# A decoder layer: two x tiles per batch loaded by ScalarE's queue, feed-forward rows turned by DMA, other lengths in retention's plan

**Profiler page.** One profiled execution on the slowest core, in us unless ns is written; L12 is line 12 of the kernel. 1 busy time (PEld: TensorE's weight loads), 2 busy tenths in 40 slices (PEclk: granted clock), 3 DMA queues, 4 the chain that ended last, 5 costly groups with the idle time before them and its releaser, 6 DMA issues. The chain is left out here.

```text
span 1773.8 us, 36662 instructions
## 1 busy us (share of the span) xinstructions
PE 1639.9 (92%) x13158; PEld 729.5 (41%) x13158; DVE 1321.0 (74%) x2954; ACT 1054.4 (59%) x1861; POOL 1079.0 (61%) x1020
## 2 busy tenths in 40 slices
PE   5999999989999999999897889999999996899997
PEld 2433344433434334343233444454454543444443
DVE  6778656777567775777835688888787776788798
ACT  6576555566555665567563366566465564555587
POOL 4078777678776778768804776886877784000044
PEclk9999999999999999999999999999999999999999
DMA  8412112221122210222235555567465441651275
GB/s 290 122 27 60 52 27 61 69 85 51 25 60 71 83 53 24 61 71 60 86 110 169 112 126 164 130 160 169 126 153 130 110 123 52 254 202 48 72 280 201
DMA packets 204383, 192.05 MB, mean 108 GB/s; under 512 B 103721, under 2 KB 154409, under 8 KB 203305
## 3 DMA queue, kind: packets, MB, share of 16 engines
q1 hardware_dynamic: 198536, 180.97, 35.5%
q10 hardware_dynamic: 5664, 8.73, 1.6%
HBM read 106.12 MB, written 38.14 MB: 81 GB/s over the span
## 5 line engine op out<-in xcount | busy, mean ns | idle before, releaser
L1183 DVE CUSTOM_DVE_ANT_0 a_mx<-a_mx,a_mqk 128x128 f32<-128x128 f32 (+3 forms) x512 | 241.8, 511 | 136.8 <-PE a_mx L1392 133.2
L998 ACT ACTIVATE a_P<-a_mx 128x512 f32<-128x512 f32 (+3 forms) x418 | 185.6, 494 | 132.5 <-PE a_mx L1410 77.1
L1406 PE MATMUL a_mx<-a_Qs,a_Ks 128*128 128x512 f16 (+3 forms) x768 | 226.5, 331 | 18.1 <-ACT a_P L998 7.8
L1392 PE MATMUL a_mx<-a_Ks,a_Qs 96*128 96x512 f16 (+3 forms) x768 | 222.4, 329 | 5.9 <-DVE a_nm L1183 2.3
L1266 POOL TENSOR_TENSOR a_P<-a_P 128x512 f32<-128x512 f32 (+3 forms) x164 | 157.6, 988 | 89.8 <-PE a_o L1422 77.3
L998 ACT ACTIVATE share<-a_mx 128x512 f32<-128x512 f32 (+3 forms) x302 | 135.3, 495 | 99.2 <-PE a_mx L1410 56.3
L1266 POOL TENSOR_TENSOR a_P<-a_P,share 128x512 f32<-128x512 f32 (+3 forms) x192 | 178.9, 961 | 23.3 <-ACT share L998 18.3
L1186 DVE TENSOR_REDUCE a_nm<-a_mx 128x1 f32<-128x512 f32 x256 | 164.7, 681 | 31.9 <-PE a_mx L1392 31.0
L2352 PE MATMUL r_pj<-r_xT,share 128*128 128x512 f16 x768 | 184.4, 379 | 3.4 <-DVE r_AD L2216 1.8
L2352 PE MATMUL r_pj<-share,cth 128*128 128x512 f16 x672 | 164.2, 385 | 10.3 <-DVE r_AD L2216 4.7
L3098 PE MATMUL f_pj<-f_xqT,f_wgu 128*128 128x512 bf16 x704 | 156.7, 379 | 0.6 <-DVE f_xqT L2982 0.6
(11 more groups left out here) (305 smaller groups left out, 3856.7 us busy)
## 6 DMA issues: line engine op xcount, KB each, us to landing
x_scratch<-rows SPq DMA_DIRECT2D x60, 256.0 KB, 2.9
rows<-x_scratch SPq DMA_DIRECT2D x56, 256.0 KB, 3.5
lead<-in_xT SPq DMA_DIRECT2D x24, 512.0 KB, 4.6
lead<-in_ctxT SPq DMA_DIRECT2D x38, 256.0 KB, 2.9
h_scratch<-f_h SPq DMA_DIRECT2D x3, 2816.0 KB, 9.1
f_h<-h_scratch SPq DMA_DIRECT2D x3, 2816.0 KB, 10.6
a_Ks<-a_kph SPq DMA_DIRECT2D x256, 32.0 KB, 1.9
a_Qs<-a_qph SPq DMA_DIRECT2D x256, 32.0 KB, 1.9
```

The source lines that it names most:

```text
L998: act.activation(Pf[pf.at[key]][:, off:512], pb[:, off:512], ACT.Exp).then_inc(p_exp, 1)
L1183: dve.tensor_tensor_reduce(bank_of(it)[:, 0:n], bank_of(it)[:, 0:n], mqk[:, 512 - n:512], 1.0, -3e38, ALU.add, ALU.max, nm[:, col:col + 1] ...
L1392: pe.matmul(pb[:, 0:n], Qs[s][0:96, j, qt * P:(qt + 1) * P], Ks[s][0:96, j, hf * 512:hf * 512 + n], start=True, stop=True).then_inc(max_mm, 1)
L1406: m = pe.matmul(pb[:, off:512], Ks[s][:, j, kt * P:(kt + 1) * P], Qs[s][:, j, qb * 512 + off:(qb + 1) * 512], start=True, stop=not diag)
```

**Timings so far.**

- time, median of 3 runs: 1779.34 us (1777.58 to 1780.52)
- the profiled execution: 1775.6 us, span 1773.8 us
- TensorE matmul busy: 1639.9 us (92%)
- VectorE busy: 1321.0 us (74%)
- ScalarE busy: 1054.4 us (59%)
- GpSimd busy: 1079.0 us (61%)
- granted TensorE clock, mean: 0.985
- attention, retention, gate and up, down: about 0 to 960, 960 to 1517, 1517 to 1675, 1675 to 1774 us

**Task.**

```python
x = layernorm(x + attn(x, ...))            # causal softmax attention, scores times a gate per head
x = layernorm(x + retention(x, ctx, ...))  # q from x; k, v from ctx; decay mask; norm per head; silu gate
x = layernorm(x + ffn(x, ...))

def ffn(x, clip_x, clip_down, w_gate, w_up, w_down):
    xq = act_fake_quant(x, clip_x[0])      # round(x / scale), one scale for the whole tensor
    gate = einsum('bsh,ih->bsi', xq, weight_fake_quant(w_gate))
    up = einsum('bsh,ih->bsi', xq, weight_fake_quant(w_up))
    h = act_fake_quant(silu(gate) * up, clip_down[0])
    return einsum('bsi,hi->bsh', h, weight_fake_quant(w_down))
```

**Modification.** The third and fourth x tile of each next batch (batches 1 to 3) are loaded from ScalarE's queue. In retention's plan the DMA transposes of k and of the rows count 1.25 us of SyncE and 2.2 us to landing, and not 2.4 and 2.6. In the feed-forward, the rows of blocks 1 to 7 are turned by a DMA transpose from `xqb` to `xqT`, issued by SyncE; block 0 is turned by TensorE as before.

```diff
 def loadx(b, k, place):
-        W.append((place, lambda: put("SP", ("loadx", b, k), 0.48, lambda: after(3.4, landed), lambda: room(stage),
+        W.append((place, lambda: put("ACT" if k > 1 else "SP", ("loadx", b, k), 0.53, lambda: after(3.9, landed), lambda: room(stage),
                                      lambda: stage.take(key))))
 (attention, ScalarE)
+            elif kind == "loadx":
+                b, k = key
+                i, prior = stage.at[("x", b, k)], stage.before[("x", b, k)]
+                if prior:
+                    w.wait_ge(*stage_free(prior))
+                act.dma_start(stageb[i][:, :], A["xT"][b, k * P:(k + 1) * P, :]).then_inc(x_in[i], 16)
 (retention's plan)
-            put("SP", ("kt", b, t), 2.4, lambda: after(2.6, kt_in), lambda: half_done(b - 1, t // 4))
+            put("SP", ("kt", b, t), 1.25, lambda: after(2.2, kt_in), lambda: half_done(b - 1, t // 4))
...
-            put("SP", ("xt", *key), 2.4, lambda: after(2.6, lambda: done.add(("xT", *key))),
+            put("SP", ("xt", *key), 1.25, lambda: after(2.2, lambda: done.add(("xT", *key))),
 (the feed-forward's plan)
         def made():
             xq.give(src)
-            copier[src] = "copy.a" if src[1] and lighter() else "copy.d"
-            put("ACT" if copier[src] == "copy.a" else "DVE", (copier[src], src), 0.5 if copier[src] == "copy.a" else 0.36, copied,
-                lambda: has("sdrmm") if src[1] == 1 else src[1] < 2 or has(("upmm", src[1] - 2, IT - 1)))
+            put("DVE", ("copy.d", src), 0.36, copied)
...
+        def landed():
+            xq.give(src)
+            done.add(("copy", src))
+
+        def whole():
+            done.add(("whole", src))
+            if src[1]:
+                put("SP", ("turnd", src), 1.25, lambda: after(1.8, landed),
+                    lambda: has("sdrmm") if src[1] == 1 else has(("upmm", src[1] - 2, IT - 1)))
+        N.append((place - 0.12, lambda: integers(src, 512, ready, whole)))
+        if src[1]:
+            return
         pe_item(T, place, ("turn", src), 0.24, made, lambda: room(tr) and has(("whole", src)), lambda: tr.take(src))
 (the feed-forward, SyncE)
+            elif kind == "turnd":
+                src = key[0]
+                w.wait_ge(*made_whole(src))
+                copy_free(w, src)
+                sp.dma_start_transpose(target(src), xqb[xq.at[src]][:, :]).then_inc(turn_in[4 * (src[1] % 2) + src[2]], 16)
```

More of the change, by code:

```diff
@@ L2485, in ffn_plan @@
     pj, tr, xq, i8 = Slots(6), Slots(2), Slots(4), Slots(3)
-    done, copier, caster = set(), {}, {}
+    done, caster = set(), {}
     T, G, N = [], [], []
@@ L2511, in copied @@
             done.add(("copy", src))
-        N.append((place - 0.12, lambda: integers(src, 512, ready, lambda: done.add(("whole", src)))))
+        def landed():
[9 more added lines that the diff above has]
+            return
         pe_item(T, place, ("turn", src), 0.24, made, lambda: room(tr) and has(("whole", src)), lambda: tr.take(src))
@@ L2722, in ffn_plan @@
             assert num.setdefault(it, n) == n or it[0] == "top", it
-    return flow.order, flow.yields, num, copier, caster, pj, tr, xq, i8
+    return flow.order, flow.yields, num, caster, pj, tr, xq, i8
 def ffn_phase(nc, A, x2d, hd, amax, wsc, wq, keep, out):
@@ L2728, in ffn_phase @@
     sb = ph.sb
-    order, yields, num, copier, caster, pj, tr, xq, i8 = ffn_plan()
+    order, yields, num, caster, pj, tr, xq, i8 = ffn_plan()
     identb, identf, ones, sig = keep.identb, keep.identf, keep.ones, keep.sig
@@ L2756, in ffn_phase @@
     d_in = [ph.sem(f"d{i}_in") for i in range(4)]
+    turn_in = [ph.sem(f"turn{i}_in") for i in range(8)]
     spilled, back_in = ph.sems("spill0 spill1 spill2"), ph.sems("back0 back1 back2")
     turn_mm, gate_mm, up_mm, top_mm, sdr_mm, d_mm = ph.sems("turn_mm gate_mm up_mm top_mm sdr_mm d_mm")
-    round_act, cast_act, copy_act, silu_act, sd_act, tn_act = ph.sems(
-        "round_act cast_act copy_act silu_act sd_act tn_act")
+    round_act, cast_act, silu_act, sd_act, tn_act = ph.sems(
+        "round_act cast_act silu_act sd_act tn_act")
     top_dve, cast_dve, copy_dve, gsc_pool, h_dve = ph.sems(
@@ L2815, in place_free, with turned @@
         elif xq.before[src]:
-            w.wait_ge(turn_mm, num[("turn", xq.before[src])])
+            w.wait_ge(*turned(xq.before[src]))
     def target(src):
         return xqT[src[1] % 2][:, :, src[2] * P:(src[2] + 1) * P]
+    def turned(src):
+        if src[1]:
+            return turn_in[4 * (src[1] % 2) + src[2]], 16 * ((src[1] + 1) // 2)
+        return turn_mm, num[("turn", src)]
     def copied(src):
-        kind = copier[src]
-        return (copy_act if kind == "copy.a" else copy_dve), num[(kind, src)]
+        return turned(src) if src[1] else (copy_dve, num[("copy.d", src)])
     def after(key):
@@ L2922, in scalar @@
                 act.activation(integer(src), byte(src), ACT.Copy).then_inc(cast_act, 1)
[L2923 to L2927, removed]
             elif kind == "gated":
@@ L2980, in vector @@
                 w.wait_ge(turn_mm, num[("turn", src)])
-                copy_free(w, src)
                 dve.tensor_copy(target(src), turned_bank(src)).then_inc(copy_dve, 1)
```

**Outcome.** The edit saved 0.64% of the run time.

The kernel after takes 1771.3 us (median of 6 runs, 1764.64 to 1772.9), against 1780.51 us for the kernel before in the same comparison. The ratio is 0.9936, 95% interval 0.9914 to 0.9958: by the ratio 11.4 us faster, 7.5 to 15.3.

A forecast was written before the change was run, and what follows sets the result against it. TensorE was taken to set the pace in gate and up. Gains of 6.2 us there and 1 us in retention, with 0 for attention, gave 7 us off 1779.3: 1772 us, range 1763 to 1782.

The forecast's parts named there:

- The feed-forward: Gate and up: 28 of 32 row-tile turns leave TensorE's path at 0.22 us each, 6.2 us off.
- ScalarE's copies counted as nothing: Gate and up: the copies out of PSUM go too, but ScalarE was not the limit, so no gain counted.
- The DMA transposes fit into the block before: Gate and up: transposes land after 3.4 us, within some 8 us ahead; a 9.1 us spill should not stop TensorE.
- Retention, 1 us: Retention: shorter lengths alter only the order; TensorE idles 3.1 of 150 us in its middle, so 1 us off.
- Attention taken as 0 on average: Attention: two of four tile loads change queues; the new order shifts 9.4 us idle of 250 either way, 0 counted.
- the main risk: Attention: worse order, or ScalarE standing at two loads for a buffer; 12 us cost, about 1784 us; slower overall 0.14.
- The sum: Whole kernel: 6.2 us from gate and up plus 1 us from retention, 7 us off 1779.3, so 1772 us.

**Why the prediction was right, and one term of it wrong.**

**The feed-forward: right, and the main cause of the outcome.** The forecast was that 28 turns of 0.22 us (four 128x128 transposes each) leave TensorE's path, 6.2 us. With the feed-forward part alone the kernel took 1773.5 us against 1779.0 us, ratio 0.9962, which is 6.8 us (3.6 to 9.8; the medians lie 5.4 us apart), and the stretch of gate and up went from 158.0 to 151.5 us. With TensorE made to turn the tiles again beside the DMA, the stretch was back at 157.7 us and the ratio at 1.0001 (1781.6 against 1780.6 us). So what pays is TensorE's time for the turns: it was busy for all of the 158 us there, and the granted clock was 1.00, the upper of its two levels, with and without them.

The Trainium skill, TensorE: Matmul & The Clock Gate, section Part 4: PE-mode transpose, gives about 275 ns for a 128x128 bf16 transpose in one kernel's context. The records of before show 219 ns each, but the four of a tile overlap and took 0.22 us of the chain together. The latency of one is not what it costs in a dense stream.

**ScalarE's copies counted as nothing: right.** ScalarE made 28 copies of 0.60 us before. With those gone and the turns still on TensorE nothing was gained.

**The DMA transposes fit into the block before: right.** They landed after 2.5 us, 5.9 us at most behind a spill, and TensorE never waited for one. The last of a block was issued 7 to 8 us before the block's end. The prediction had put the last turn of a block of before at 1549 us, 8 us ahead of the next block; that gap in the chain is the third of four, and the fourth lay at 1550.8 us, 6 us ahead. The margin held all the same.

**Retention, 1 us: not told apart from nothing.** With retention's lengths alone the kernel took 1778.05 us against 1778.95, ratio 0.999 (0.9977 to 1.0002). In the traces the middle of retention was at least 2 us shorter with the new lengths (474.4 and 475.2 us against 477.4 and more) and its end about 2 to 3 us longer (37.7 and 38.5 against 35.3 to 35.8); why the end grew stays open.

**Attention taken as 0 on average: the step that failed.** The prediction treated it as a new order that can fall either way and named a loss as the main risk. With the attention part alone (the two loads on ScalarE's queue, with their lengths) the kernel took 1775.6 us against 1779.0 us, by the ratio 2.8 us less (0.9984, 0.997 to 0.9998); with the lengths alone and the loads on SyncE's queue it was no faster (ratio 1.0001). TensorE's idle time in attention was 44.7 to 46.7 us in four traces with attention as before and 41.9 us with the attention part alone. In the kernel before, the third and fourth tile of batch 1 stood 10 to 11 us behind q and k copies in SyncE's queue after their buffers had come free; ScalarE stood 0.96 and 1.32 us for them with exponentials behind it, and TensorE then 3.4 us. The prediction had looked at shares of idle time in 250 us and not at this wait. Taking the loads out of that queue removes the wait in the trace; that attention's whole gain is this wait is not shown. With the loads issued early by ScalarE in the old order the ratio was 0.9995 (0.9984 to 1.0007): the wait was gone, but in the next two batches ScalarE stood about 1.1 us at each load for its buffer, and TensorE 1.7 to 1.8 us behind it. That is the loss which the prediction had named. With the attention part alone ScalarE stood at its loads as well, 4.8 us in all, and attention was shorter even so.

The Trainium skill, DMA: Bandwidth & Descriptors, section Issuing engines are not separate DMA queues, says that issuing from several engines only saves the sequencer's time for issuing. What this trace adds is the wait in the queue: the load itself took 0.53 us of SyncE's queue, but with its buffer free it stood some 10 us behind work that was queued earlier.

**The sum.** 7 us were forecast and the ratio gives 11.4 us (7.5 to 15.3); the parts alone give 6.8 + 2.8 + 1.8 = 11.4 us. The difference of 4 us is mostly attention's 2.8. That the measured 1771.3 us lies within 1 us of the 1772 forecast is partly luck: the kernel before had a median 1.2 us higher in the comparison than the 1779.3 from which the 7 us were taken, and the gain was larger than 7.

**What to carry to other kernels.**

Where TensorE sets the pace without a gap, work that it does only to move data is worth what it takes on the chain of work, and no more; a DMA transpose cost TensorE nothing here, where it was issued well ahead of its use, and the view of TensorE's waits is where to check that. When a load changes queues, look at when its buffer comes free, at what stands before it in the old queue and at who waits behind its consumer, and not at the load's own length. On an engine that computes, a load that stands for its buffer holds up the work behind it (1.1 us a load here). To see where time went, measure between events of the program; fixed windows of time compare different work.

**What the runs showed of the hardware that was not expected.**

A DMA transpose from SBUF to SBUF of a 128x512 bf16 tile landed after a median of 2.5 us and took a median of 1.26 us of SyncE's queue (up to 2.3), and the 28 of them raised the DMA share of gate and up from 0.37 to 0.53 without slowing TensorE's matmuls (0.216 us each in the kernel before, 1.73 us for 8, and 0.216 us in the kernel after, 18.97 us for a block of 88). Between traces with the same attention order, attention differed by up to 4.7 us (859.2 to 863.9 us). TensorE's busy time for the same matmuls differed by more (812.5 to 818.8 us), at a granted clock of 0.99 in the shortest and 0.98 in the longest, and its idle time by only 2 us. In gate and up the three traces whose first 20 us had a granted clock of 0.92 to 0.93 took 159.1 to 159.4 us with the turns on TensorE, against 157.7 to 158.0 us at 1.00. So a stretch of a single trace that is 3 us longer or shorter, as retention's was here, may be the clock's, and TensorE's idle time told the two orders of attention apart better than the length did.
